# A fused attention and feed-forward kernel: the second norm turned behind the state sums, a mix in two halves, the last output in column halves

## The chip, the cores and the metric

The kernel runs on all 8 cores of one Trainium2 chip. Each core takes two of the 16 sequences and all weights; no core talks to another. The metric is device time in microseconds of the slowest core, the median over runs. Engines are named as in the profile: PE (TensorE), DVE (VectorE), ACT (ScalarE), POOL (GpSimd), SP (SyncE).

## What is computed

One transformer layer in float32 on x of 16 x 1024 x 256: `x = x + attn(ln(x))`, then `x = x + ffn(ln(x))`. Cut to what matters:

```python
phi_q, phi_k = elu(ln(x) @ W_q.T) + 1, elu(ln(x) @ W_k.T) + 1      # 16 heads of 16
y = (phi_q @ S_prefix + tril(phi_q @ phi_k.T) @ v) / denom          # linear attention, by chunks
x = x + y @ W_o.T
u = ln(x); u_prev = u shifted by one token
xr, xk = mu_r * u + (1 - mu_r) * u_prev, mu_k * u + (1 - mu_k) * u_prev
x = x + sigmoid(xr @ W_r.T) * (square(relu(xk @ W_k.T)) @ W_v.T)
```

S_prefix and the denominator's prefix are running sums over earlier chunks.

## The kernel before

A core's 2048 tokens are eight groups (MACROS) of two tiles of 128 tokens. Every engine has its own instruction list, written out by hand, and the engines meet at semaphores; an engine that waits holds up all that stands behind it on its list. Most products of the groups run in split form: each factor is a rounded high part plus a low rest, three products in place of one, so a projection of a group is a run of 12 products (`by_feature`, `by_token`). The low rests are DVE's (`rest_x`, `rest_xk`, `rest_xr`, `rest_act`, `rest_y`), the high parts ACT's (`round_x` and so on).

The start (weights turned on PE, groups 0 and 1) is written out, then a loop runs passes i = 2 to 7 on each engine. In pass i PE does, in this order: `queries(i)`, `attend(i-1, 0)`, `keys(i)`, `ffn_keys(i-2)`, `attend(i-1, 1)`, `values(i)`, `turn_y(i-1)`, `ffn_gate(i-2)`, `turn_keys(i)`, `project_out(i-1)`, `scores(i, 0)`, `state_products(i, 0)`, `turn_x(i+1)`, `ffn_values(i-2)`, `scores(i, 1)`, `turn_x2(i-1)`, `state_products(i, 1)`. Pass 2 is a little different: `turn_x2(0)` stands between its queries and `attend(1, 0)`. So a pass of the third group (group 2) is pass 2.

`scores`, `state_products` and `attend` use parts of the PE array (32x32, 128x32 and 128x64 in the profile's rows); projections and turnings (transposes) use all of it (128*128). `turn_x2(i-1)` (L1296) turns the second norm `xn2` into PSUM; ACT's `keep_x2T` (L540, L544) copies it to `x2T`; DVE's `time_shift` (L882) forms `shift`, `mix` (L893) forms `xk` and `xr`, each by two instructions, one for each half of the 256 features; ACT rounds them, DVE takes the rests `xk_lo` (L902) and `xr_lo` (L910), and `ffn_keys` (L1123, reading `xk_hi`) and `ffn_gate` need them on PE. `normalise` (L838 to L844) divides the attention sums. POOL's `run_state` (L383, L387) adds up the running sums and writes the masked states that `attend` reads.

Behind the loop the last group goes tile by tile: `turn_y_last`, `project_out_last`, `turn_x2_last`, `ffn_keys_last`, `ffn_gate_last`, `ffn_values_last` on PE, `gate_last` on DVE (L993 the gate, L998 the last sum), and an output DMA for each tile on SP. `ffn_keys(6)` stands there between the two turnings of `y`.

## Time and profile before

| | |
|---|---|
| median of 3 runs | 167.33 us (166.9 to 167.66) |
| the profiled execution | 167.37 us, span of its slowest core 165.6 us (all cores 164.6 to 165.6) |
| busy: PE, PE weight loads | 156.3 us (94%), 140.7 us (85%) |
| busy: DVE, ACT, POOL | 140.0 us (85%), 118.7 us (72%), 62.4 us (38%) |
| DMA | 6.51 MB, 12.7% of 16 engines' span on the kernel's queue |
| granted PE clock | 1.00 on all cores |
| chain that ended last, by engine | PE 63%, DVE 15%, issue 10%, DMA 5%, POOL 3% |

A busy share is an average over stages with different limits, so the page's totals say little of one edit. The views to read with it are the busy time by stretch, the timelines of single engines with the idle time ahead of an instruction (in brackets, with what ended it), and the DMA issues. An engine's matmuls overlap in the rows: the length of a step on PE is read from the start of its first row to the start of the next step's first row.

### The profile page before, as it was taken

The numbers are of one execution on the slowest core, as the hardware profiler recorded it, in microseconds if no ns is written. First come the engines' busy times: TensorE is split into PE (matmuls) and PEld (weight loads), VectorE is DVE, ScalarE is ACT, GpSimd is POOL, SyncE is SP. The second block draws the span as 40 slices with busy tenths as digits, with TensorE's granted clock in tenths as the row PEclk, the third lists the DMA queues.
The fourth block names the chain that finished last, engine by engine and source line by source line (L and its number), as shares of the span: only waits on it lengthen the run. The fifth ranks groups of instructions, "written<-read, shape, count | busy, mean of one in ns | idle before, by whom it ended". The sixth has DMA issues, their size and how long they took to land.

```text
span 165.6 us, 7412 instructions; the slowest of 8 cores (164.6 to 165.6 us)
## 1 busy us (share of the span) xinstructions
PE 156.3 (94%) x3140; PEld 140.7 (85%) x3140; DVE 140.0 (85%) x367; ACT 118.7 (72%) x300; POOL 62.4 (38%) x76
## 2 busy tenths in 40 slices
PE   5998999998799999999999999999999999989992
PEld 5997787787799799989998899989998999868881
DVE  5569988878999988998899889998899886899764
ACT  8754965785597776986889876978698679833350
POOL 5496267324071445153432346134605440410200
PEclk9999999999999999999999999999999999999999
DMA  4793000020000000130004000400010001101012
GB/s 133 171 283 111 4 4 4 6 65 2 4 0 4 4 6 0 57 79 4 0 6 131 4 0 0 116 21 4 4 63 6 4 0 33 39 4 65 0 34 97
DMA packets 6849, 6.51 MB, mean 39 GB/s; under 512 B 928, under 2 KB 6816, under 8 KB 6816
## 3 DMA queue, kind: packets, MB, share of 16 engines
q1 hardware_dynamic: 6816, 6.03, 12.7%
q8 instruction: 25, 0.41, 1.1%
q14 instruction: 8, 0.07, 0.1%
HBM read 3.93 MB, written 2.10 MB: 36 GB/s over the span
## 4 chain that ended last, share of the span: by engine, by line
PE 63%; DVE 15%; issue 10%; DMA 5%; POOL 3%; ACT 1%; SPq 1%; DVEq 0%; POOLq 0%
PE bank L1123 15%; PE bank L1132 12%; PE bank_scores L1227 5%; DMA x_sb<-in_L_attn_x_dram 5%; PE bank_kv L1206 4%; PE bank_y L1265 4%; PE bank_y L1253 4%; PE bank_y L1132 3%; PE bank L1296 2%; DVE phi_k L806 2%; PE bank L1190 2%; PE bank L1162 2%; PE bank L1277 1%; DVE stats L769 1%; PE bank L1140 1%
## 5 line engine op out<-in xcount | busy, mean ns | idle before, releaser
L522 ACT ACTIVATE v_pair<-bank 32x128 f32<-32x128 f32 x120 | 32.8, 273 | 2.7
L357 POOL TENSOR_TENSOR rstd<-ve,minus_half 128x2 f32<-128x2 f32 x15 | 12.5, 834 | 36.7 <-DVE ve L778 36.4
L364 POOL TENSOR_TENSOR q_par<-phi_q,par_mask 128x1024 f32<-128x1024 f32 x8 | 15.5, 1941 | 18.8 <-DVE xr_lo L910 17.4
L387 POOL TENSOR_TENSOR state<-kv_run,pair_mask 128x544 f32<-128x544 f32 x15 | 17.2, 1148 | 1.2
L515 ACT ACTIVATE v_state<-bank 32x512 f32<-32x512 f32 (+3 forms) x32 | 16.1, 576 | 1.9 <-PE bank L1132 1.8
L383 POOL TENSOR_TENSOR kv_run<-kv_raw,kv_run 128x136 f32<-128x136 f32 x13 | 7.0, 535 | 24.4 <-ACT kv_raw L502 15.1
L1123 PE MATMUL bank<-xT_hi,w_hi 128*128 128x256 f32 x64 | 14.3, 305 | 0.0
L1227 PE MATMUL bank_scores<-q_par,phi_k 32*32 32x64 f32 x1024 | 13.9, 222 | 0.2 <-issue 0.2
L1227 PEld LDWEIGHTS bank_scores<-q_par,phi_k 32*32 32x32 f32 x1024 | 11.2, 103 | 2.6 <-issue 0.7
L1123 PE MATMUL bank<-xT_hi,w_lo 128*128 128x256 f32 x64 | 12.8, 281 | 0.0
L1123 PE MATMUL bank<-xT_lo,w_hi 128*128 128x256 f32 x64 | 12.7, 280 | 0.0
L816 DVE TENSOR_TENSOR probs<-bank_scores,causal 128x512 f32<-128x512 f32 x16 | 11.0, 690 | 1.4 <-PE bank_scores L1227 1.3
L1253 PE MATMUL bank_y<-v_pair,probs 128*32 128x68 f32 x480 | 10.6, 226 | 1.1 <-DVE yn L844 0.8
L1206 PE MATMUL bank_kv<-v_state,k_par 128*32 128x68 f32 x512 | 10.9, 224 | 0.0
L1123 PEld LDWEIGHTS bank<-xT_hi,w_hi 128*128 128x128 f32 x64 | 9.7, 188 | 1.2
L1253 PEld LDWEIGHTS bank_y<-v_pair,probs 128*32 128x32 f32 x480 | 7.9, 109 | 3.3 <-issue 1.3
L1265 PE MATMUL bank_y<-state,q_par 128*64 128x68 f32 x232 | 10.4, 230 | 0.0
L1206 PEld LDWEIGHTS bank_kv<-v_state,k_par 128*32 128x32 f32 x512 | 8.2, 108 | 2.1 <-issue 1.2
L1123 PEld LDWEIGHTS bank<-xT_hi,w_lo 128*128 128x128 f32 x64 | 9.8, 188 | 0.0
L1123 PEld LDWEIGHTS bank<-xT_lo,w_hi 128*128 128x128 f32 x64 | 9.8, 188 | 0.0
L1265 PEld LDWEIGHTS bank_y<-state,q_par 128*64 128x64 f32 x232 | 8.3, 136 | 1.5
L532 ACT ACTIVATE yT_hi<-bank 128x512 fp32r<-128x512 f32 x7 | 4.2, 597 | 7.2 <-PE bank L1277 7.2
(195 smaller groups left out, 449.1 us busy)
## 6 DMA issues: line engine op xcount, KB each, us to landing
x_sb<-in_L_attn_x_dram SPq DMA_DIRECT2D x8, 256.0 KB, 4.1
out_dram<-out_sb SPq DMA_DIRECT2D x7, 256.0 KB, 2.2
w_nat<-in_L_attn_W_q_dram SPq DMA_DIRECT2D x1, 256.0 KB, 3.2
w_nat<-in_L_attn_W_k_dram SPq DMA_DIRECT2D x1, 256.0 KB, 6.5
w_nat<-in_L_attn_W_v_dram SPq DMA_DIRECT2D x1, 256.0 KB, 7.9
w_nat<-in_L_attn_W_o_dram SPq DMA_DIRECT2D x1, 256.0 KB, 8.4
w_nat<-in_L_ffn_W_r_dram SPq DMA_DIRECT2D x1, 256.0 KB, 8.6
w_nat<-in_L_ffn_W_k_dram SPq DMA_DIRECT2D x1, 256.0 KB, 8.8
```

Of the source, the lines that this page charges most:

```text
L357: g.tensor_tensor(out[:, :], ve[:, :], minus_half[:, :], ALU.pow).then_inc(signal, 1)
L364: g.tensor_tensor(q_par[:, m % 2].rearrange("p b g r q -> p (b g) r q"), phi_q[:, :, :].rearrange("p b (g q) -> p (b g) q", q=CHUNK).unsqu ...
L387: g.tensor_tensor(by_slot(n), wide(kv_run[:, n % 2]), slot_mask, ALU.mult).then_inc(state_ready, 1)
L515: a.activation(v_state[rows, m % 2, :, c, :, 0:DH], heads[rows], ACT.Copy).then_inc(v_ready, 1)
L522: a.activation(v_pair[key_rows(slot, c), m % 2, c].rearrange("p t b r s w -> p (t b) r s w")[:, :, :, slot, 0:DH], pairs[c * CHUNK:(c + 1) ...
L816: v.tensor_tensor(probs[:, t].rearrange("p l h b r q -> p l (h b r) q"), bank_scores[:, :, t * half:(t + 1) * half].rearrange("p l (g q) - ...
L1123: last = mm(ps[:, m], w[:, n, c, m * P:(m + 1) * P], o[:, c], start=j == 0, stop=j == len(parts) - 1)
L1132: last = mm(ps[:, t], o[:, c, t * P:(t + 1) * P], w[:, n, c], start=j == 0, stop=j == len(parts) - 1)
L1206: last = mm(ps_kv[32 * g:32 * g + 32, blk], k_par[:, m % 2, par, t, at:at + 32], heads[:, blk, g, par], start=blk == 0 and par == 0, stop= ...
L1227: last = mm(bank_scores[key_rows(slot, c), low, at:at + 2 * CHUNK], phi_k[rows, blk, first:first + CHUNK], q_par[rows, m % 2, blk, t * CHU ...
L1253: mm(ps_y[n][rows, g:g + SLOTS], probs[:, t, c % 2, c // 2, blk, par], v_pair[:, m % 2, c, t, blk, par], start=half == 0 and blk == 0, sto ...
L1265: last = mm(ps_y[n][2 * low * CHUNK:2 * (low + 1) * CHUNK, g:g + SLOTS], q_par[:, m % 2, blk, t * CHUNKS + c].rearrange("p r q -> p (r q)" ...
```

## The change

Four edits. **PE order:** in each pass `state_products(i, 1)` goes ahead of `turn_x2(i-1)`; in pass 2 `attend(1, 0)` goes ahead of `turn_x2(0)`. ACT's and DVE's lists follow: in the pass's end two of the last four pair copies go ahead of `keep_x2T`, and in pass 2 `keep_x2T(0)` goes behind `raw(2, ps_q ...)`, `normalise(1, 0)` ahead of `time_shift(0)`, `normalise(1, 1)` ahead of `f_low(1)`. **Mix:** the first half of `xr` is mixed at the end of the pass before, in front of `rest_xk`; the second half stays. **Group 7:** two pair copies of the last chunk go from ACT to DVE, with a semaphore of their own. **The end:** the products of `ffn_keys(6)` stand around `turn_y_last(1)` and start at the first half of `xk`; the second tile's values are multiplied, gated, added and stored in two halves of 128 columns, and the first tile's values and output go ahead of the second tile's gate.

```diff
@@ PSUM tiles of the last group
-        last_fo = [bank[1][:, 0:D], bank_scores[:, 0, 0:D]]
+        last_fo = [bank[1][:, 0:D]]
+        end_fo = [bank_scores[:, 0, 0:P], bank_scores[:, 1, 0:P]]
@@ sync
-            for t in range(TILES):
-                sp.wait_ge(out_ready, LAST + 1 + t)
-                sp.dma_start(out_m[LAST][:, t], out_sb[:, LAST % 2, t]).then_inc(out_stored[LAST % 2], 16)
+            sp.wait_ge(out_ready, LAST + 1)
+            sp.dma_start(out_m[LAST][:, 0], out_sb[:, LAST % 2, 0]).then_inc(out_stored[LAST % 2], 16)
+            for h in range(2):
+                at = slice(h * P, (h + 1) * P)
+                sp.wait_ge(out_ready, LAST + 2 + h)
+                sp.dma_start(out_m[LAST][:, 1, at], out_sb[:, LAST % 2, 1, at]).then_inc(out_stored[LAST % 2], 16)
@@ scalar
             values_for_pairs(1, (3,))
-            keep_x2T(0)
             for i in range(2, MACROS):
...
                 raw(i, ps_q, q_relu, q_exp, pe_q, phi_q_ready, q_raw_ready)
                 if i == 2:
+                    keep_x2T(0)
                     round_xk(0)
...
                     values_for_pairs(i, (2,))
+                    values_for_pairs(i, (3,), (0, 1))
                 else:
                     copy_sums(TILES * i)
-                    values_for_pairs(i, (1, 2, 3))
+                    values_for_pairs(i, (1, 2))
+                    act.wait_ge(v_last_ready, 2)
+                    values_for_pairs(i, (3,), (0, 1))
                 keep_x2T(i - 1)
                 if i < LAST:
-                    values_for_pairs(i, (3,))
+                    values_for_pairs(i, (3,), (2, 3))
@@ vector
+            def last_pairs(c, slots):
+
+                dve.wait_ge(v_ready, COPIES * LAST + CHUNKS)
+                pairs = ps_v.rearrange("p t (b s r d) -> p (t b) s r d", s=SLOTS, r=2, d=DH)
+                for slot in slots:
+                    v.tensor_copy(
...
+                        pairs[c * CHUNK:(c + 1) * CHUNK, :, slot]).then_inc(v_last_ready, 1)
...
-            def mix(m, mu, out, read, signal):
+            def mix(m, mu, out, read, signal, halves=range(KB)):
...
-                for c in range(KB):
+                for c in halves:
...
+            def gate_end():
+
+                dve.wait_ge(tanh_ready, LAST + 2)
+                for h in range(2):
+                    at = slice(h * P, (h + 1) * P)
+                    dve.wait_ge(pe_fo, LAST + 2 + h)
+                    v.scalar_tensor_tensor(out=gated[:, 1, at], in0=tanh_r[:, 1, at], scalar=1.0,
+                                           in1=end_fo[h], op0=ALU.add, op1=ALU.mult).then_inc(gated_ready, 1)
+                    dve.wait_ge(gated_ready, LAST + 2 + h)
+                    v.tensor_tensor(out_sb[:, LAST % 2, 1, at], gated[:, 1, at], x2[:, LAST % 2, 1, at],
+                                    ALU.add).then_inc(out_ready, 1)
...
             f_high(1)
+            normalise(1, 0)
             time_shift(0)
             mix(0, mu_k_sb, xk, xk_hi_ready, xk_ready)
+            mix(0, mu_r_sb, xr, xr_hi_ready, xr_ready, (0,))
             for i in range(2, MACROS):
-                normalise(i - 1, 0)
                 if i == 2:
                     rest_xk(0)
+                    normalise(1, 1)
                     f_low(1)
-                mix(i - 2, mu_r_sb, xr, xr_hi_ready, xr_ready)
+                else:
+                    normalise(i - 1, 0)
+                mix(i - 2, mu_r_sb, xr, xr_hi_ready, xr_ready, (1,))
                 feature_map(i, q_exp, q_relu, phi_q, q_raw_ready, (q_par_ready,), phi_q_ready)
-                if i == 2:
-                    normalise(1, 1)
                 rest_xr(i - 2)
...
                     residual(i - 3)
+                if i == LAST:
+                    last_pairs(3, (2, 3))
                 residual1(i - 1)
...
                 if i <= SPLIT:
+                    mix(i - 1, mu_r_sb, xr, xr_hi_ready, xr_ready, (0,))
                     rest_xk(i - 1)
...
-            for t in range(TILES):
-                gate_last(t)
+            gate_last(0)
+            gate_end()
@@ tensor
                     if t == 0 and half == 1 and m >= 1:
-                        pe.wait_ge(v_ready, COPIES * (m + 1))
+                        pe.wait_ge(v_ready, COPIES * (m + 1) - (2 if m == LAST else 0))
+                        if m == LAST:
+                            pe.wait_ge(v_last_ready, 2)
...
+            def ffn_values_end():
+
+                pe.wait_ge(act_k_ready, LAST + 2)
+                for h in range(2):
+                    for c in range(KB):
+                        last = mm(end_fo[h], act_k[:, c, P:2 * P], f_t[:, FV - FR, c, h * P:(h + 1) * P],
+                                  start=c == 0, stop=c == KB - 1)
+                    last.then_inc(pe_fo, 1)
...
                 queries(i)
+                attend(i - 1, 0)
                 if i == 2:
                     turn_x2(0)
-                attend(i - 1, 0)
...
                 scores(i, 1)
+                state_products(i, 1)
                 turn_x2(i - 1)
-                state_products(i, 1)
             attend(LAST, 0)
             attend(LAST, 1)
             turn_y_last(0)
-            ffn_keys(LAST - 1)
+            pe.wait_ge(xk_ready, KB * (LAST - 1) + 1)
+            mm(ps_fk[:, 0], f_t[:, FK - FR, 0, 0:P], xk[:, 0], start=True, stop=False)
+            pe.wait_ge(xk_ready, KB * LAST)
+            mm(ps_fk[:, 0], f_t[:, FK - FR, 1, 0:P], xk[:, 1], start=False, stop=True)
+            mm(ps_fk[:, 1], f_t[:, FK - FR, 0, P:2 * P], xk[:, 0], start=True, stop=False)
             turn_y_last(1)
+            mm(ps_fk[:, 1], f_t[:, FK - FR, 1, P:2 * P], xk[:, 1], start=False, stop=True).then_inc(pe_fk, 1)
...
             turn_x2_last(1)
-            for t in range(TILES):
-                ffn_keys_last(t)
-                ffn_gate_last(t)
-            for t in range(TILES):
-                ffn_values_last(t)
+            ffn_keys_last(0)
+            ffn_gate_last(0)
+            ffn_keys_last(1)
+            ffn_values_last(0)
+            ffn_gate_last(1)
+            ffn_values_end()
```

On PE, the end of pass 2 (`bank0<-ident,xn2` is `turn_x2(1)`, `bank_kv` the state products, `bank1<-xT_hi,w_hi` the first of twelve query products). Before:

```order
L1132 MATMUL bank2<-f_lo,act_hi 128x256 x2
L1132 MATMUL bank2<-f_hi,act_lo 128x256 x2
L1227 MATMUL bank_scores<-q_par,phi_k 32x64 x32
L1296 MATMUL bank0<-ident,xn2 128x128 x4
L1206 MATMUL bank_kv<-v_state,k_par 32x68 x16
L1123 MATMUL bank1<-xT_hi,w_hi 128x256 x2
```

Now:

```order
L1167 MATMUL bank2<-f_lo,act_hi 128x256 x2
L1167 MATMUL bank2<-f_hi,act_lo 128x256 x2
L1262 MATMUL bank_scores<-q_par,phi_k 32x64 x32
L1241 MATMUL bank_kv<-v_state,k_par 32x68 x16
L1333 MATMUL bank0<-ident,xn2 128x128 x4
L1158 MATMUL bank1<-xT_hi,w_hi 128x256 x2
```

The turning has gone behind the state products and stands right ahead of the queries. It is the same in every pass; in the last one `attend(7, 0)` follows it in place of queries.

On DVE, the start of pass 2 (`den`, `rden`, `yn` are one `normalise`). Before:

```order
L893 SCALAR_TENSOR_TENSOR xk<-shift,mu_k_sb,x2T 128x256 x2
L838 TENSOR_SCALAR den<-bank_y 128x16
L840 RECIPROCAL rden<-den 128x16
L844 TENSOR_TENSOR yn<-bank_y,rden 128x256
L902 TENSOR_TENSOR xk_lo<-xk,xk_hi 128x512
L751 TENSOR_TENSOR f_lo<-f_t,f_hi 128x512
L893 SCALAR_TENSOR_TENSOR xr<-shift,mu_r_sb,x2T 128x256 x2
L806 SCALAR_TENSOR_TENSOR phi_q<-q_exp,q_relu 128x512
L838 TENSOR_SCALAR den<-bank_y 128x16
L840 RECIPROCAL rden<-den 128x16
L844 TENSOR_TENSOR yn<-bank_y,rden 128x256
L910 TENSOR_TENSOR xr_lo<-xr,xr_hi 128x512
```

Now:

```order
L862 TENSOR_TENSOR yn<-bank_y,rden 128x256
L900 TENSOR_TENSOR shift<-x2T 128x512
L911 SCALAR_TENSOR_TENSOR xk<-shift,mu_k_sb,x2T 128x256 x2
L911 SCALAR_TENSOR_TENSOR xr<-shift,mu_r_sb,x2T 128x256
L920 TENSOR_TENSOR xk_lo<-xk,xk_hi 128x512
L856 TENSOR_SCALAR den<-bank_y 128x16
L858 RECIPROCAL rden<-den 128x16
L862 TENSOR_TENSOR yn<-bank_y,rden 128x256
L759 TENSOR_TENSOR f_lo<-f_t,f_hi 128x512
L911 SCALAR_TENSOR_TENSOR xr<-shift,mu_r_sb,x2T 128x256
L824 SCALAR_TENSOR_TENSOR phi_q<-q_exp,q_relu 128x512
L928 TENSOR_TENSOR xr_lo<-xr,xr_hi 128x512
```

The first `normalise` now ends ahead of `shift`, the second stands ahead of `f_lo`, and one half of `xr` stands on either side of them.

On PE, the last group from its first turning of `xn2`. Before:

```order
L1365 MATMUL bank1<-ident,xn2 128x128 x2
L1147 MATMUL bank_y<-f_t,act_k 128x256 x4
L1365 MATMUL bank_scores<-ident,xn2 128x128 x2
L1375 MATMUL bank3<-xk,f_t 128x128 x4
L1385 MATMUL bank0<-f_t,xr 128x256 x2
L1375 MATMUL bank_kv<-xk,f_t 128x128 x4
L1385 MATMUL bank2<-f_t,xr 128x256 x2
L1393 MATMUL bank1<-f_t,act_k 128x256 x2
L1393 MATMUL bank_scores<-f_t,act_k 128x256 x2
```

Now:

```order
L1402 MATMUL bank1<-ident,xn2 128x128 x2
L1182 MATMUL bank_y<-f_t,act_k 128x256 x4
L1402 MATMUL bank_scores<-ident,xn2 128x128 x2
L1412 MATMUL bank3<-xk,f_t 128x128 x4
L1422 MATMUL bank0<-f_t,xr 128x256 x2
L1412 MATMUL bank_kv<-xk,f_t 128x128 x4
L1430 MATMUL bank1<-f_t,act_k 128x256 x2
L1422 MATMUL bank2<-f_t,xr 128x256 x2
L1439 MATMUL bank_scores<-f_t,act_k 128x128 x4
```

The first tile's values (`bank1<-f_t,act_k`) moved ahead of the second tile's gate (`bank2<-f_t,xr`), and the second tile's values are four products of 128 columns in place of two of 256.

## Rows read from the trace of the kernel before

**Rows 1.** Busy time by stretch; columns: stretch, length, engines, clock, DMA share, GB/s.
```profile
38.00:56.37 18.37, 16.93 (x380) 15.09 (x377) 17.30 (x43) 13.80 (x35) 6.17 (x7) 1.00 0.01 3
...
74.23:92.06 17.83, 17.83 (x389) 16.41 (x389) 15.86 (x40) 14.50 (x40) 7.01 (x8) 1.00 0.12 33
```

**Rows 2.** Timeline, PE, pass 6: start, length, line, operation, count.
```profile
123.04 0.69 PE L1206 MATMUL bank_kv<-v_state,k_par 128*32 128x68 f32 x32
123.66 0.66 PE L1162 MATMUL bank<-ident,xn 128*128 128x128 f32 x4
124.07 0.48 PE L1132 MATMUL bank<-f_hi,act_hi 128*128 128x256 f32 x2
...
125.67 0.85 PE L1227 MATMUL bank_scores<-q_par,phi_k 32*32 32x64 f32 x64
126.45 0.66 PE L1296 MATMUL bank<-ident,xn 128*128 128x128 f32 x4
127.04 0.68 PE L1206 MATMUL bank_kv<-v_state,k_par 128*32 128x68 f32 x32
127.65 0.50 PE L1123 MATMUL bank<-xT_hi,w_hi 128*128 128x256 f32 x2
...
129.26 0.68 PE L1253 MATMUL bank_y<-v_pair,probs 128*32 128x68 f32 x32
...
132.00 0.40 PE L1123 MATMUL bank<-xk_hi,f_hi 128*128 128x256 f32 x2
```

**Rows 3.** Timeline, PE, end of pass 2; in brackets the idle time before.
```profile
54.01 0.85 PE L1227 MATMUL bank_scores<-q_par,phi_k 32*32 32x64 f32 x64
...
55.10 0.66 PE L1296 MATMUL bank<-ident,xn 128*128 128x128 f32 x4 [0.24 <-DVE xn L875]
```

**Rows 4.** Timeline, DVE and POOL, turn from pass 6 to 7.
```profile
126.93 1.11 POOL L387 TENSOR_TENSOR state<-kv_run,pair_mask 128x544 f32<-128x544 f32 x1
...
127.87 0.72 DVE L882 TENSOR_TENSOR shift<-x2T 128x512 f32<-128x512 f32 x1
...
130.21 0.69 DVE L902 TENSOR_TENSOR xk_lo<-xk,xk_hi 128x512 fp32r<-128x512 f32 x1 [0.70 <-ACT xk_hi L578]
```

**Rows 5.** Timeline, PE, POOL and DVE, start of pass 2.
```profile
37.58 0.66 PE L1296 MATMUL bank<-ident,xn 128*128 128x128 f32 x4 [0.61 <-DVE xn L875]
...
38.13 1.29 POOL L387 TENSOR_TENSOR state<-kv_run,pair_mask 128x544 f32<-128x544 f32 x1
...
38.99 0.98 DVE L882 TENSOR_TENSOR shift<-x2T 128x512 f32<-128x512 f32 x1 [0.54 <-ACT x2T L544]
...
40.81 0.17 DVE L838 TENSOR_SCALAR den<-bank_y 128x16 f32<-128x16 f32 x1
...
41.64 0.68 DVE L902 TENSOR_TENSOR xk_lo<-xk,xk_hi 128x512 fp32r<-128x512 f32 x1
...
45.06 0.68 DVE L910 TENSOR_TENSOR xr_lo<-xr,xr_hi 128x512 fp32r<-128x512 f32 x1
```

**Rows 6.** Timeline, PE and DVE, after the last pass.
```profile
148.61 1.99 PE L1140 MATMUL bank<-xk,f_t 128*128 128x256 f32 x8 [0.35 <-DVE xk L893]
...
150.42 0.68 DVE L936 TENSOR_TENSOR out_sb<-gated,x 128x512 f32<-128x512 f32 x1
...
151.27 0.42 DVE L942 TENSOR_TENSOR yT_lo<-bank,yT_hi 128x256 fp32r<-128x256 f32 x1 [0.17 <-ACT yT_hi L594]
```

**Rows 7.** Timeline, weight loads of PE, and DVE, the end.
```profile
159.59 0.73 PEld L1385 LDWEIGHTS bank<-f_t,xr 128*128 128x128 f32 x4 [0.15 <-DVE xr L983]
...
162.48 0.42 DVE L993 SCALAR_TENSOR_TENSOR gated<-tanh_r,bank_scores 128x256 f32<-128x256 f32 x1
162.94 0.42 DVE L998 TENSOR_TENSOR out_sb<-gated,x 128x256 f32<-128x256 f32 x1
```

**Rows 8.** DMA issues: tensors, queue, count, KB each, us to landing.
```profile
out_dram<-out_sb SPq DMA_DIRECT2D x7, 256.0 KB, 2.2
...
out_dram<-out_sb SPq DMA_DIRECT2D x2, 128.0 KB, 1.8
```

More of the change, by code:

```diff
@@ L193, in build @@
         mu_in = sem("mu_in")
+        v_last_ready = sem("v_last_ready")
         w_in = [sem(f"w_in{n}") for n in range(NW)]
@@ L326, in _ @@
                 sp.dma_start(out_m[m], out_sb[:, m % 2]).then_inc(out_stored[m % 2], 16)
-            for t in range(TILES):
-                sp.wait_ge(out_ready, LAST + 1 + t)
-                sp.dma_start(out_m[LAST][:, t], out_sb[:, LAST % 2, t]).then_inc(out_stored[LAST % 2], 16)
+            sp.wait_ge(out_ready, LAST + 1)
[4 more added lines that the diff above has]
+                sp.dma_start(out_m[LAST][:, 1, at], out_sb[:, LAST % 2, 1, at]).then_inc(out_stored[LAST % 2], 16)
             for n in range(2):
-                sp.wait_ge(out_stored[n], 16 * (MACROS // 2) + (16 if n == LAST % 2 else 0))
+                sp.wait_ge(out_stored[n], 16 * (MACROS // 2) + (32 if n == LAST % 2 else 0))
         @block.gpsimd
@@ L764, in first_pairs @@
                             pairs[c * CHUNK:(c + 1) * CHUNK, :, slot]).then_inc(v_ready, 1)
+            def last_pairs(c, slots):
[3 more added lines that the diff above has]
+                    v.tensor_copy(
+                        v_pair[key_rows(slot, c), LAST % 2, c].rearrange(
+                            "p t b r s w -> p (t b) r s w")[:, :, :, slot, 0:DH],
+                        pairs[c * CHUNK:(c + 1) * CHUNK, :, slot]).then_inc(v_last_ready, 1)
             def statistics(src, stats, signal):
@@ L1305, in ffn_keys @@
                 if live(m + 1):
-                    pe.wait_ge(v_ready, COPIES * (m + 2))
+                    pe.wait_ge(v_ready, COPIES * (m + 2) - (2 if m + 1 == LAST else 0))
                 if m == 0:
```

## The prediction

> **What bounds the kernel now.** I read the busy time by stretch first, to see which engine sets the pace where [rows 1]. In pass 4 PE is busy 17.83 of 17.83 us and DVE 15.86; in the stretch that holds pass 2 DVE is busy 17.30 of 18.37 and PE only 16.93. So from pass 3 on a gain has to take time out of PE's own list, while in pass 2 PE waits for DVE and moving PE's work there may bring nothing.
>
> Next PE's timeline where the turning stands [rows 2]. The state products take 0.62 behind scores (123.04 to 123.66) and 0.61 behind a turning (127.04 to 127.65). A run of twelve products takes 1.60 behind a turning (124.07 to 125.67) and 1.61 behind state products (127.65 to 129.26). But a turning takes 0.41 where whole-array products follow (123.66 to 124.07) and 0.59 where state products follow (126.45 to 127.04). The reader should see that the length of a step depends on its neighbour: going from whole-array work to parts of the array costs 0.18.
>
> Last, the end of pass 2 [rows 3] and the part behind the loop [rows 6, 7], where PE and DVE hand each short step to one another.
>
> **The turning behind the state sums, passes 3 to 6.** From the turning to the attention PE takes 0.59 + 0.61 + 1.61 = 2.81 now, and by the same rows 0.62 + 0.41 + 1.60 = 2.63 in the new order [rows 2]. That is 0.18 a pass, four times 0.72. It holds only if the later turning makes nobody late. It starts 0.62 later from the scores, so all that follows it on ACT and DVE does too. xk_lo ends at 130.21 + 0.69 = 130.90, which is 4.45 behind the turning's start at 126.45 [rows 2, 4]. In the new order the turning starts at 127.07 on this clock and xk_lo ends at 131.52; the products that read it would start at 132.00 - 0.18 = 131.82. The slack falls from 1.10 to 0.30, and stays positive. The first half of xr goes into time that DVE now spends waiting for ACT's rounding, 0.70 ahead of xk_lo [rows 4]. ACT's two pair copies that go ahead of its copy of the turned norm fill the time until the later turning; the two left behind it are due half an attention later. I cost both at nothing; without that cover a copy would delay xk_lo by its own length, and two of them would use up the slack.
>
> **The same edit at the end of pass 2 and of pass 7.** At the end of pass 2 PE also stalls. Scores start at 54.01 and take 0.78 (as 125.67 to 126.45), so PE was free at 54.79, and the turning starts at 55.10 because xn2 comes late [rows 2, 3]. The state products need nothing late and now fill this 0.31. With the 0.18 that gives 0.49. In pass 7 the turning ends up right ahead of the attention and adds a change of array use, 0.18 at most; but there DVE's list runs without a break from the last masking to the last key products, so I count nothing. Two pair copies go from ACT to DVE, in a gap where DVE waits for the projection.
>
> **Pass 2's new order.** The turning of xn2(0) started at 37.58 after 0.61 idle [rows 5]. Now the attention stands ahead of it. An attention takes 2.74 (129.26 to 132.00) less one run of twelve, so about 1.2 [rows 2]; half of it fills the idle time and the turning comes some 0.6 later. DVE's shift, released 1.41 behind the turning (37.58 to 38.99), comes 0.6 later too. In return the first normalise (40.81 to 41.64, 0.83 long) goes into the time ahead of the shift, of which 0.54 was idle [rows 5], and the shift is no longer held: it took 0.98 there against 0.72 in pass 6, and POOL's state write ran until 39.42 [rows 4, 5]. So DVE gains 0.83 + 0.26, loses 0.6 to the later turning and some 0.35 to the wait for the rounding of xk, which half an xr mix only partly fills, and perhaps 0.1 at xr_lo. xr_lo started at 45.06 [rows 5] and I expect it within 0.1 of that. PE gets its attention and keys earlier, but the values wait for ACT's relu, which now stands behind a later rounding of xr, so this is given back before the pass is half over. I take 0, with bounds of 0.6 either way (the turning's delay not made up at all, or all of the 0.61 idle time won).
>
> **Behind the loop.** ffn_keys(6) starts at 148.61 after 0.35 idle and holds up the second turning of y until all four products are done [rows 6]. Now it starts at the first half of xk, and the turning stands ahead of the fourth product, so it comes about 0.8 earlier. DVE, though, does the last sum of group 5 ahead of the rest of y: it starts at 150.42 and blocks for 0.61 (0.68 less the overlap with the next instruction), so the rest can start at 151.03 in place of 151.27 [rows 6]. Gain 0.24, which the projection, the norm and all products behind pass on. More would need an earlier DVE; less than nothing I exclude, since no step of the chain became longer.
>
> At the end the chain is a gate at 162.48 and a sum that ends at 162.94 + 0.42 = 163.36, 0.88 for 256 columns [rows 7]. For 512 columns the same sum takes 0.68 [rows 6], so 256 columns fewer save 0.26 and 128 columns should take 0.29. PE's wait of 0.15 ahead of the second gate's products [rows 7] goes too, since the first tile's values now stand there. If the second half's products end 0.15 earlier, its gate starts at 162.33 and its sum ends at 162.33 + 0.29 + 0.04 + 0.29 = 162.95; if DVE is kept by the first half, at about 163.1. I take a gain of 0.35; the bounds are -0.2 (both halves start together at 162.33, 1.24 for four short steps) and 0.41.
>
> The last transfer falls from 128 to 64 KB. 256 KB land in 2.2, 128 KB in 1.8 [rows 8]; along that line 64 KB would land in 1.6, and if the time hangs on the number of packets (128 rows either way) in 1.8. I take 0.1, between 0 and 0.2. SP issues one more DMA, between two sums, where it waits. [...]
>
> **Sum.** 0.72 + 0.49 + 0 + 0.24 + 0.35 + 0.10 = 1.90. The profiled execution took 167.37, so 165.47; the median shown is 167.33, 0.04 under it, which gives **165.4 us**, 1.1% faster. A measurement of this kernel can tell about 0.5%, 0.84 us, from no change.
>
> **Rivals.**
> *The change of array use isn't saved, or the slack of 0.30 isn't there.* Then passes 3 to 6 and the 0.18 of pass 2 bring nothing and 1.00 is left: 166.3. For it: the slack is a quarter of what it was, and other slacks shrink with it. Against: the two orders stand side by side in rows 2. Chance 0.15.
>
> *Pass 2 gets longer.* The turning's 0.6 isn't made up, and DVE, which is busy nearly all of that stretch, hands it to everyone: 1.30 is left, 166.0. For it: the second normalise now stands ahead of f_lo and xr. Against: the hold on the shift goes. Chance 0.15.
>
> *Slower: POOL holds the later shift.* The shift took 0.26 longer where it lay beside POOL's state write [rows 4, 5]. In pass 6 that write runs from 126.93 to 128.04 and the shift starts at 127.87; in the new order the shift starts at 128.49, 0.45 behind the write's end [rows 4]. If the write came later by more than 0.45 against PE, the shift could be held for up to 1.11; less the slack of 0.30 that stalls PE by 0.81 in each of passes 3 to 7, 4.05 in all, and against 1.90 the kernel ends 2.15 slower, at 169.5. Nothing moves the write in the lists, so 0.05. The Trainium skill (SBUF — State Buffer, Terms) says that DVE and GpSimd take a shared port pair in turn, held for a whole instruction; the 0.98 of the held shift [rows 5] agrees, as it ended 0.55 after the write did.
>
> *Nothing measurable.* Several of these together, or the end's halves bringing nothing: 166.6 to 168. Chance 0.10.
>
> **How the numbers follow.** Forecast 0.55 (164.7 to 165.9 by the bounds of its own terms); the two weaker gains 0.30; no change 0.10; slower 0.05. The low end takes the forecast with 0.6 from pass 2 and the best end: 164.7. The high end takes in both weaker gains and stops at 166.6; what lies beyond is the last two cases, some 0.15. Faster by over 0.5% means under 166.49: the forecast, and nearly all of the weaker gains, 0.82. Within 0.5%: 0.11. Slower: 0.07.
>
> **What would show it.** On PE, a pass from queries to queries of 17.65 in place of 17.83, the turning 0.41 long and queries right behind it, no idle time ahead of ffn_keys; queries(3) some 0.5 earlier than 56.30, with xr_lo of pass 2 near 45.06; the rest of y right behind DVE's sum; the last sum ending about 0.6 closer to the last key products of the loop. A stall on PE ahead of ffn_keys, a shift of over 0.9 in passes 3 to 6, or xr_lo at 45.6 would prove a rival right.

## The result, and the profile after

The changed kernel takes 165.62 us (median of 4 runs, 165.27 to 165.81) beside 167.46 for the kernel before on the same chip: ratio 0.9896, 95% interval 0.9879 to 0.9913. A second measurement gave 165.81 and 0.9884 (0.9848 to 0.9919). The forecast was 165.4. The profiled execution has a span of 164.0 us on its slowest core (162.9 to 164.0), 1.6 under that of before. PE is busy 155.5 us (95%), DVE 140.6 (86%), ACT 118.6 (72%), POOL 62.4 (38%).

Line numbers below are those of each kernel itself: in the changed one `turn_x2` is L1333, the state products L1241, whole-array products by feature L1158, by token L1167. The busy time by stretch, from queries to queries, passes 2 to 6 (columns: stretch, length, then the busy time of PE, PE's weight loads, DVE, ACT and POOL with counts, granted clock, DMA share, GB/s), after:

```profile
35.35:55.91 20.56, 18.57 (x397) 16.91 (x393) 18.59 (x50) 15.35 (x41) 6.72 (x8) 1.00 0.06 16
55.91:73.66 17.75, 17.75 (x391) 16.44 (x390) 15.78 (x40) 14.61 (x39) 6.98 (x8) 1.00 0.11 33
73.66:91.32 17.66, 17.66 (x391) 16.41 (x390) 15.82 (x40) 14.60 (x39) 7.05 (x8) 1.00 0.11 33
...
108.97:126.63 17.66, 17.66 (x391) 16.41 (x390) 15.83 (x40) 14.59 (x39) 7.22 (x8) 1.00 0.06 18
```

Passes 4 to 6 take 17.65 to 17.66, as forecast; pass 3 is 0.09 longer. PE is still busy without a break, so the 0.18 came out of its own list. PE at the end of pass 6, after, against [rows 2]:

```profile
124.83 0.85 PE L1262 MATMUL bank_scores<-q_par,phi_k 32*32 32x64 f32 x64
125.61 0.68 PE L1241 MATMUL bank_kv<-v_state,k_par 128*32 128x68 f32 x32
126.22 0.66 PE L1333 MATMUL bank<-ident,xn 128*128 128x128 f32 x4
126.63 0.49 PE L1158 MATMUL bank<-xT_hi,w_hi 128*128 128x256 f32 x2
...
130.98 0.40 PE L1158 MATMUL bank<-xk_hi,f_hi 128*128 128x256 f32 x2
```

From start to start the state products take 0.61 and the turning 0.41. The first products that read xk (130.98) start with no idle time ahead. What feeds them, on DVE and POOL:

```profile
127.64 0.69 DVE L900 TENSOR_TENSOR shift<-x2T 128x512 f32<-128x512 f32 x1 [0.64 <-ACT x2T L549]
...
129.16 0.48 DVE L911 SCALAR_TENSOR_TENSOR xr<-shift,mu_r_sb,x2T 128x256 f32<-128x256 f32 x1
129.95 0.69 DVE L920 TENSOR_TENSOR xk_lo<-xk,xk_hi 128x512 fp32r<-128x512 f32 x1 [0.30 <-ACT xk_hi L583]
...
131.38 1.04 DVE L911 SCALAR_TENSOR_TENSOR xr<-shift,mu_r_sb,x2T 128x256 f32<-128x256 f32 x1
```

```profile
126.08 1.11 POOL L392 TENSOR_TENSOR state<-kv_run,pair_mask 128x544 f32<-128x544 f32 x1
...
131.03 1.11 POOL L392 TENSOR_TENSOR state<-kv_run,pair_mask 128x544 f32<-128x544 f32 x1
```

xk_lo ends at 130.64, 0.34 ahead of the first products of xk (forecast 0.30). POOL's write ends at 127.19, 0.45 ahead of the shift, which takes 0.69: it is not held. The first half of xr lies in what was a wait of 0.70 ahead of xk_lo [rows 4]; 0.30 of it is left. The end of pass 2 on PE, after, against [rows 3]:

```profile
54.11 0.85 PE L1262 MATMUL bank_scores<-q_par,phi_k 32*32 32x64 f32 x64
54.89 0.68 PE L1241 MATMUL bank_kv<-v_state,k_par 128*32 128x68 f32 x32
55.50 0.65 PE L1333 MATMUL bank<-ident,xn 128*128 128x128 f32 x4
55.91 0.49 PE L1158 MATMUL bank<-xT_hi,w_hi 128*128 128x256 f32 x2
```

The stall of 0.31 is filled. queries(3) start at 55.91, 0.39 earlier than before, and as queries(2) started 0.06 later (35.35 against 35.29) the stretch is 0.45 shorter. The start of pass 2, PE's waits first, then DVE's, against [rows 5]:

```profile
42.67 0.50 PE L1158 MATMUL bank<-xk_hi,f_hi 128*128 128x256 f32 x2 [1.16 <-DVE xk_lo L920]
...
45.64 0.50 PE L1167 MATMUL bank<-w_hi,xT_hi 128*128 128x256 f32 x2 [0.83 <-ACT relu_k L555]
```

```profile
39.62 0.69 DVE L900 TENSOR_TENSOR shift<-x2T 128x512 f32<-128x512 f32 x1 [0.29 <-ACT x2T L549]
...
41.92 0.69 DVE L920 TENSOR_TENSOR xk_lo<-xk,xk_hi 128x512 fp32r<-128x512 f32 x1 [0.30 <-ACT xk_hi L583]
...
45.14 0.69 DVE L928 TENSOR_TENSOR xr_lo<-xr,xr_hi 128x512 fp32r<-128x512 f32 x1
```

The turning comes 0.62 later (38.20 against 37.58) and the shift 0.63 later; no longer beside POOL's write, which ends at 39.47, the shift takes 0.69 in place of 0.98. xr_lo starts at 45.14 (45.06 before): what PE wins by the earlier attention it stands idle for later, 1.16 and 0.83, where it stood idle 0.61, 0.79 and 0.41 before. Behind the loop, DVE and then PE, against [rows 6]:

```profile
147.62 0.25 DVE L858 RECIPROCAL rden<-den 128x16 f32<-128x16 f32 x1
148.05 0.42 DVE L862 TENSOR_TENSOR yn<-bank_kv,rden 128x256 f32<-128x256 f32 x1 [0.18 <-DVE rden L858]
...
149.51 0.68 DVE L954 TENSOR_TENSOR out_sb<-gated,x 128x512 f32<-128x512 f32 x1
150.11 0.42 DVE L960 TENSOR_TENSOR yT_lo<-bank,yT_hi 128x256 fp32r<-128x256 f32 x1
150.54 0.42 DVE L970 TENSOR_TENSOR x<-x_sb,bank_y 128x256 f32<-128x256 f32 x1
```

```profile
148.95 0.41 PE L1382 MATMUL bank<-ident,yn 128*128 128x128 f32 x2 [0.23 <-DVE yT_lo L960]
149.19 0.60 PE L1523 MATMUL bank<-xk,f_t 128*128 128x256 f32 x2
149.44 0.59 PE L1392 MATMUL bank_y<-w_hi,yT_hi 128*128 128x256 f32 x2
```

As forecast, the rest of y (150.11) starts right behind the sum of group 5, without its former wait for ACT. But from xk(6) (146.63 here, 147.68 before) to the first residual sum (150.54, 151.61) are 3.91 us where there were 3.93: the 0.24 did not arrive. Two rows say where it was lost. DVE stands idle 0.18 between two steps of its own normalise, where the usual distance leaves 0.04, and the fourth key product (149.19) stands ahead of the output projection, whose last products end at 150.50; so the residual sum starts 0.43 behind the rest of y where it started 0.34 behind it, a wait of 0.09. The end on DVE, against [rows 7], and the DMA issues, against [rows 8]:

```profile
160.84 0.29 DVE L1025 SCALAR_TENSOR_TENSOR gated<-tanh_r,bank_scores 128x128 f32<-128x128 f32 x1 [0.50 <-PE bank_scores L1439]
161.16 0.29 DVE L1028 TENSOR_TENSOR out_sb<-gated,x 128x128 f32<-128x128 f32 x1
161.37 0.28 DVE L1025 SCALAR_TENSOR_TENSOR gated<-tanh_r,bank_scores 128x128 f32<-128x128 f32 x1
161.68 0.29 DVE L1028 TENSOR_TENSOR out_sb<-gated,x 128x128 f32<-128x128 f32 x1
```

```profile
out_dram<-out_sb SPq DMA_DIRECT2D x1, 128.0 KB, 1.7
out_dram<-out_sb SPq DMA_DIRECT2D x2, 64.0 KB, 1.6
```

The last sum ends at 161.97. From there to the end of the span are 2.03 us, 2.24 before (165.6 less 163.36). The 1.60 of the two spans are made up so: 0.45 to queries(3), 0.63 in passes 3 to 6 (four times 0.18 less the 0.09 of pass 3), 0.02 behind the loop, 0.32 in the end, 0.21 in the last transfer and 0.03 in pass 7; 0.06 goes back for the later start.

### The profile page after: what moved, and what is told of

Read it like the earlier page. It is cut to its first block, busy times and chain, and to the rows that moved or that the text cites. A ratio compares the mean times of both kernels' runs of the same rounds, so it can differ in the third digit from the quotient of the medians.

```text
span 164.0 us, 7429 instructions; the slowest of 8 cores (162.9 to 164.0 us)
## 1 busy us (share of the span) xinstructions
PE 155.5 (95%) x3144; PEld 141.5 (86%) x3144; DVE 140.6 (86%) x371; ACT 118.6 (72%) x298; POOL 62.4 (38%) x76
## 3 DMA queue, kind: packets, MB, share of 16 engines
HBM read 3.93 MB, written 2.10 MB: 37 GB/s over the span
## 4 chain that ended last, share of the span: by engine, by line
PE 74%; DVE 11%; issue 8%; ACT 4%; POOL 2%; DVEq 0%; POOLq 0%
PE bank L1167 16%; PE bank L1158 15%; PE bank_scores L1262 7%; PE bank_y L1167 5%; PE bank_kv L1241 5%; PE bank_y L1302 4%; PE bank_y L1290 4%; PE bank_kv L1188 3%; PE bank L1197 3%; PE bank L1333 2%; PE bank L1225 2%; PE bank L1314 1%; DVE shift L900 1%; DVE xk L911 1%; POOL q_par L369 1%
## 5 line engine op out<-in xcount | busy, mean ns | idle before, releaser
L527 ACT ACTIVATE v_pair<-bank 32x128 f32<-32x128 f32 x118 | 32.2, 273 | 2.7
L362 POOL TENSOR_TENSOR rstd<-ve,minus_half 128x2 f32<-128x2 f32 x15 | 12.0, 799 | 35.6 <-DVE ve L796 35.5
L1158 PE MATMUL bank<-xT_hi,w_hi 128*128 128x256 f32 x64 | 14.3, 304 | 0.2 <-DVE xT_lo L816 0.2
L1158 PE MATMUL bank<-xT_hi,w_lo 128*128 128x256 f32 x64 | 12.8, 281 | 0.0
L1158 PE MATMUL bank<-xT_lo,w_hi 128*128 128x256 f32 x64 | 12.7, 280 | 0.0
L1241 PE MATMUL bank_kv<-v_state,k_par 128*32 128x68 f32 x512 | 10.9, 224 | 0.0
L1158 PEld LDWEIGHTS bank<-xT_hi,w_hi 128*128 128x128 f32 x64 | 9.7, 189 | 1.0 <-issue 0.3
L1158 PEld LDWEIGHTS bank<-xT_hi,w_lo 128*128 128x128 f32 x64 | 9.8, 189 | 0.0
L1158 PEld LDWEIGHTS bank<-xT_lo,w_hi 128*128 128x128 f32 x64 | 9.8, 188 | 0.0
L1241 PEld LDWEIGHTS bank_kv<-v_state,k_par 128*32 128x32 f32 x512 | 8.2, 108 | 1.6 <-issue 0.2
L911 DVE SCALAR_TENSOR_TENSOR xr<-shift,mu_r_sb,x2T 128x256 f32<-128x256 f32 x14 | 9.4, 680 | 0.0
```

The costliest lines, as they stand in the source:

```text
L362: g.tensor_tensor(out[:, :], ve[:, :], minus_half[:, :], ALU.pow).then_inc(signal, 1)
L527: a.activation(v_pair[key_rows(slot, c), m % 2, c].rearrange("p t b r s w -> p (t b) r s w")[:, :, :, slot, 0:DH], pairs[c * CHUNK:(c + 1) ...
L911: v.scalar_tensor_tensor(out=out[:, c], in0=shift[:, c], scalar=mu[:, c:c + 1], in1=x2T[:, m % 2, c, 0:MACRO], op0=ALU.mult, op1=ALU.add). ...
L1158: last = mm(ps[:, m], w[:, n, c, m * P:(m + 1) * P], o[:, c], start=j == 0, stop=j == len(parts) - 1)
L1241: last = mm(ps_kv[32 * g:32 * g + 32, blk], k_par[:, m % 2, par, t, at:at + 32], heads[:, blk, g, par], start=blk == 0 and par == 0, stop= ...
```

## The experiments

Cores of one program begin queries(2) at different times (34.27 to 35.35 in the changed kernel), and the time is that of the latest core. So beside the ratio the mean span of the eight cores is given where it says more (median over runs; before: 165.2, changed: 163.57 in its second measurement).

**The order alone**, on the kernel before:

```diff
                 scores(i, 1)
-                turn_x2(i - 1)
                 state_products(i, 1)
+                turn_x2(i - 1)
```

> The kernel before with the state sums ahead of the turning in every pass, and nothing else. Theory (the edits on ACT and DVE pay for the later turning): ACT's four pair copies stand behind its copy of the turned norm and end about 3.97 behind the scores' start, while the second half of the attention wants them at 3.70, so PE stalls 0.25 to 0.3 in each pass and the 0.18 is lost again; ratio 0.998 to 1.002, 167.1 to 167.8. Rival (the slack is ample and the order alone is the gain): no stall ahead of or within the attention, passes of 17.66, ratio 0.993.

168.51 us, ratio 1.0060 (1.0042 to 1.0079): slower, and by more than the theory had it; passes of 18.04 to 18.08. The later turning puts ACT's copy x2T later, and the four pair copies behind it are now late for the attention. PE, then ACT, in this kernel:

```profile
129.98 0.45 PE L1253 MATMUL bank_y<-v_pair,probs 128*32 128x68 f32 x16
130.60 0.44 PE L1253 MATMUL bank_y<-v_pair,probs 128*32 128x68 f32 x16 [0.18 <-ACT v_pair L522]
```

```profile
129.37 1.17 ACT L522 ACTIVATE v_pair<-bank 32x128 f32<-32x128 f32 x4
```

The attention breaks in two, queries and attention take 3.22 in place of 2.84, and the 0.18 saved turns into a loss of 0.2 a pass.

**Order and pair copies**: to the same kernel the split of the last chunk's copies is added.

```diff
                     values_for_pairs(i, (2,))
+                    values_for_pairs(i, (3,), (0, 1))
...
                 if i < LAST:
-                    values_for_pairs(i, (3,))
+                    values_for_pairs(i, (3,), (2, 3))
```

> As the order alone, but with two of the last four pair copies ahead of ACT's copy of the turned norm. Theory: the stall in the attention goes and the gain of the order comes out, ratio 0.993 to 0.995; if the mix of xr in one piece keeps ACT's relu too long, PE waits up to 0.1 a pass ahead of the values and the ratio is 0.996. Rival (the mix in halves is what frees the order): ratio 0.998 or more, with idle time on PE ahead of the products of xk or of the values in each pass.

167.67 us, ratio 1.0022 (1.0005 to 1.0040). My theory fell; the rival held. Passes are 17.97. The attention is whole again, but a wait stands further on. DVE, ACT and PE in this kernel:

```profile
96.50 1.44 DVE L894 SCALAR_TENSOR_TENSOR xr<-shift,mu_r_sb,x2T 128x256 f32<-128x256 f32 x2
```

```profile
97.97 0.63 ACT L571 ACTIVATE xr_hi<-xr 128x512 fp32r<-128x512 f32 x1 [0.60 <-DVE xr L894]
98.51 0.58 ACT L550 ACTIVATE relu_k<-bank 128x512 f32<-128x512 f32 x1
```

```profile
99.14 0.51 PE L1133 MATMUL bank<-w_hi,xT_hi 128*128 128x256 f32 x2 [0.23 <-ACT relu_k L550]
```

xr is mixed in one piece of 1.44 beside POOL's write, ACT's rounding of it waits 0.60, relu stands behind that on ACT's list, and PE's values wait for relu.

**Order, pair copies and halves**, and **the halves alone**. On the two kernels (order and pairs; before), the same edit (the new argument of `mix` is left out here):

```diff
-                mix(i - 2, mu_r_sb, xr, xr_hi_ready, xr_ready)
+                mix(i - 2, mu_r_sb, xr, xr_hi_ready, xr_ready, (0, 1) if i == 2 else (1,))
...
                 if i <= SPLIT:
+                    mix(i - 1, mu_r_sb, xr, xr_hi_ready, xr_ready, (0,))
                     rest_xk(i - 1)
```

> The kernel before with three parts of the change: state sums ahead of the turning, the pair copies of the last chunk in two pieces, and from the third pass on xr mixed in two halves, one on either side of the pass. Theory (the order pays only once ScalarE's copies and VectorE's mix make room for it): passes of 17.65 to 17.70 us, some 0.9 us off, ratio 0.9935 to 0.995. Rival (passes gain only together with the new second pass or the last group's reordering): ratio 0.998 to 1.002, passes above 17.80.

> The kernel before with xr mixed in two halves from the third pass on, and nothing else. Theory (the halves only make room; the order is what saves time): passes of 17.83 as before, ratio 0.999 to 1.001. Rival (the halves by themselves shorten the pass, by ending VectorE's long mix beside POOL): passes below 17.75, ratio under 0.997.

With all three 166.25 us, ratio 0.9909 (0.9875 to 0.9943), mean span 163.88. The halves alone: 167.35, 0.9982 (0.9956 to 1.0008), mean span 165.18, as before. The stretches of pass 4 with all three, then with the halves alone:

```profile
73.87:91.53 17.66, 17.66 (x392) 16.41 (x390) 15.84 (x40) 14.60 (x39) 7.04 (x8) 1.00 0.11 33
```

```profile
74.53:92.37 17.84, 17.84 (x396) 16.41 (x389) 15.86 (x40) 14.51 (x40) 7.03 (x8) 1.00 0.12 33
```

Both theories held in the passes. The first ratio is better than I had written, since the expectation left out the end of pass 2: from queries(2) to queries(7) this kernel takes 91.13 (35.70 to 126.83), and 92.34 with the halves alone (35.69 to 128.03). Of these 1.21, 0.49 lie in pass 2 and 0.72 in passes 3 to 6, the two terms of the prediction. So the ladder of mean spans is 165.2, order 166.08, pair copies 165.44, halves 163.88. In passes 3 to 6 the order pays only beside its two companions (18.06, 17.97, 17.65 a pass). At the end of pass 2 it pays by itself: queries(2) to queries(3) take 20.53 with the order alone, 21.01 before. The order with the halves but without the copies was not run.

**The turning back ahead of the state products in passes 3 to 6**, on the changed kernel:

```diff
-                state_products(i, 1)
-                turn_x2(i - 1)
+                if 3 <= i <= 6:
+                    turn_x2(i - 1)
+                    state_products(i, 1)
+                else:
+                    state_products(i, 1)
+                    turn_x2(i - 1)
```

> The changed kernel with the turning of the second norm ahead of the state sums again in passes 3 to 6 alone. Theory (a change of array use on PE costs 0.18 and one fewer is made): a pass goes from 17.67 back to 17.83 and the kernel is 0.6 to 0.7 us slower than the changed one, ratio to the kernel before about 0.9935. Rival (the order within a pass is worth nothing and the gain comes from the end of pass 2 and from behind the loop): passes stay at 17.67, ratio 0.990.

166.60 us, ratio 0.9955 (0.9940 to 0.9971). PE in this kernel:

```profile
90.87 0.66 PE L1333 MATMUL bank<-ident,xn 128*128 128x128 f32 x4
91.46 0.68 PE L1241 MATMUL bank_kv<-v_state,k_par 128*32 128x68 f32 x32
92.07 0.50 PE L1158 MATMUL bank<-xT_hi,w_hi 128*128 128x256 f32 x2
```

```profile
106.84 0.69 DVE L834 TENSOR_TENSOR probs<-bank_scores,causal 128x512 f32<-128x512 f32 x1 [0.26 <-issue]
```

0.59 and 0.61 in place of 0.61 and 0.41: the 0.18 is back, everything else being the changed kernel's. The passes take 17.91, 17.83, 17.96 and 17.83, which is 0.16 to 0.18 more in each and 0.13 on top in pass 5. So the kernel is 0.8 to 1.0 slower than the changed one, more than I had written. The 0.13 goes with a pause of DVE in that pass (second view): xn2 ends at 108.77 and the turning starts at 108.83, 0.92 behind the scores in place of 0.79. The changed kernel has the same pause, but there the state products stand ahead of the turning, as at the end of pass 2, and its pass 5 takes 17.65.

**Pass 2 begun as before**, the rest as changed (on each engine the lines of pass 2 put back):

```diff
                 queries(i)
-                attend(i - 1, 0)
                 if i == 2:
                     turn_x2(0)
+                attend(i - 1, 0)
```

> The changed kernel with the start of pass 2 as it was before: turning ahead of the attention, ACT's copy ahead of the queries' feature maps, both normalise steps where they stood, xr of group 0 in one piece. Theory (DVE sets the pace there, so the new order wins nothing): xr_lo of pass 2 within 0.1 of 45.1, ratio within 0.001 of the changed kernel's 0.9896. Rival (the attention in the idle time is worth part of the 0.61): 0.3 to 0.6 us slower, ratio 0.9915 to 0.993. Other rival (the new order costs): ratio 0.987.

165.38 us, ratio 0.9885 (0.9864 to 0.9907). It loses nothing, so the rival that the new place of the attention is worth 0.3 to 0.6 fell; xr_lo starts 9.76 behind queries(2), 9.79 in the changed kernel. That it wins can't be told from the ratios, whose intervals overlap, but the stretches show it, in two places: pass 3 is 0.09 shorter than the changed kernel's (17.65 or 17.66 on all cores, against 17.73 to 17.75), and the stretch behind the loop 0.14. DVE behind the loop in this kernel, on core 0:

```profile
146.54 0.25 DVE L858 RECIPROCAL rden<-den 128x16 f32<-128x16 f32 x1
146.83 0.42 DVE L862 TENSOR_TENSOR yn<-bank_kv,rden 128x256 f32<-128x256 f32 x1
...
148.89 0.42 DVE L960 TENSOR_TENSOR yT_lo<-bank,yT_hi 128x256 fp32r<-128x256 f32 x1
149.32 0.42 DVE L970 TENSOR_TENSOR x<-x_sb,bank_y 128x256 f32<-128x256 f32 x1
```

The pause ahead of yn is not there, and from xk(6) (145.55) to the residual sum are 3.77, 0.16 less than before the change. In the changed kernel DVE has three such pauses, on all eight cores; the third is the row at 148.05 above:

```profile
65.47 0.69 DVE L824 SCALAR_TENSOR_TENSOR phi_k<-k_exp,k_relu 128x512 f32<-128x512 f32 x1 [0.28 <-issue]
...
106.09 0.69 DVE L834 TENSOR_TENSOR probs<-bank_scores,causal 128x512 f32<-128x512 f32 x1 [0.26 <-issue]
```

All seven profiled kernels that begin pass 2 the new way show the three, and none of the seven that begin it as before.

**The key products whole**, ahead of the second turning of y, on the changed kernel:

```diff
-            pe.wait_ge(xk_ready, KB * (LAST - 1) + 1)
...
+            ffn_keys(LAST - 1)
             turn_y_last(1)
-            mm(ps_fk[:, 1], f_t[:, FK - FR, 1, P:2 * P], xk[:, 1], start=False, stop=True).then_inc(pe_fk, 1)
```

> The changed kernel with the four key products of group 6 as one step ahead of the second turning of y, as before. The prediction's step: 0.24 us slower than the changed kernel, ratio 0.9910. The trace of the changed kernel says otherwise (the first residual sum of the last group began only 0.04 earlier than the loop's gain explains): 0.0 to 0.1 slower, ratio 0.990.

166.00 us, ratio 0.9911 (0.9896 to 0.9926), mean span 163.56; from xk(6) to the residual sum 3.93. In the changed kernel the split is worth 0.02. With the products whole, the rest of y waits for ACT's yT_hi as before the change (it starts at 150.30, yT_hi ends at 150.27), which hides the pause; with the split, DVE is what is waited for and pays it.

**The sum of group 5 later.** The last group gets a buffer of its own for x2, so the sum need not stand ahead of its residuals; it goes between the two last norms, and the fourth key product goes behind the first output projection:

```diff
-            residual(LAST - 2)
             rest_y_last(1)
             residual1_last(0)
             residual1_last(1)
             normal2_last(0)
+            residual(LAST - 2)
             normal2_last(1)
...
-            mm(ps_fk[:, 1], f_t[:, FK - FR, 1, P:2 * P], xk[:, 1], start=False, stop=True).then_inc(pe_fk, 1)
             project_out_last(0)
+            mm(ps_fk[:, 1], f_t[:, FK - FR, 1, P:2 * P], xk[:, 1], start=False, stop=True).then_inc(pe_fk, 1)
```

> The changed kernel with a buffer of its own for the last group's x2, so that DVE's last sum of group 5 can stand between the two second norms, where DVE waits for POOL, and with the fourth key product behind the first projection. Theory (the rest of y waits for that sum on DVE, and the projection stands behind the fourth product on PE): the rest of y starts 0.3 earlier, the first residual sum 0.2 to 0.25 earlier, everything behind it with it, ratio 0.988 to 0.9885. Rival (PE's ffn_gate and the values of group 6 set the pace there): the sums move but the end doesn't, ratio 0.9896.

165.35 us, ratio 0.9874 (0.9860 to 0.9887), mean span 163.19. DVE in this kernel:

```profile
149.88 0.42 DVE L961 TENSOR_TENSOR yT_lo<-bank,yT_hi 128x256 fp32r<-128x256 f32 x1 [0.22 <-ACT yT_hi L600]
150.22 0.41 DVE L969 TENSOR_TENSOR x_end<-x_sb,bank_y 128x256 f32<-128x256 f32 x1
```

The residual sum now comes 0.34 behind the rest of y, with no wait for PE, and 3.53 behind xk(6) (146.69): 0.38 less than in the changed kernel, more than the 0.2 to 0.25 expected. By the rows 0.29 of it is the earlier rest of y (3.19 behind xk(6) in place of 3.48) and 0.09 the wait for the projection; the two edits were not run apart. So DVE's sum, more than PE's order, held this stretch.

**The end whole**, with PE's new order kept, and **one store for both halves**:

```diff
-            gate_end()
+            gate_last(1)
...
-            ffn_values_end()
+            ffn_values_last(1)
```

```diff
-            for h in range(2):
...
+            sp.wait_ge(out_ready, LAST + 3)
+            sp.dma_start(out_m[LAST][:, 1], out_sb[:, LAST % 2, 1]).then_inc(out_stored[LAST % 2], 16)
```

(The first also stores the tile whole.)

> The changed kernel with the second tile's values, gate, last sum and output in one piece again; the first tile's values still stand ahead of the second tile's gate. Theory (half-size steps of 0.29 in place of 0.42, and a smaller last transfer): the last sum ends 0.1 to 0.2 later and the transfer lands 0.1 to 0.2 later, 0.2 to 0.4 us slower than the changed kernel, ratio about 0.9915. Rival (the order of the first tile's values is the whole gain): ratio 0.9896.

> The changed kernel with gate and sum in halves, but one output transfer of 128 KB for the second tile. Theory (the time to landing falls with the bytes along the line 256 to 128 KB): lands in 1.8 in place of 1.6, 0.2 us slower, ratio 0.9908. Rival (fixed cost, one store or two makes no difference): ratio within 0.0003 of 0.9896, landing the same.

End whole: 165.96 us, ratio 0.9913 (0.9899 to 0.9927). One store: 166.15, 0.9918 (0.9905 to 0.9932); its 128 KB landed in 1.7, not 1.8. From the first residual sum to the end of the last sum are 11.75 before, 11.51 with the end whole, 11.43 as changed: PE's order brought 0.24 and the halves 0.08. From the last sum to the end of the span, on average over the cores, are 2.25 and 2.21 in these two, against 2.05 as changed and 2.04 in its second profile. All seven profiled kernels that end with one store of 128 KB have 2.21 to 2.25 there, and all seven with the split store 2.03 to 2.06. So the smaller last transfer is worth some 0.18; the halved gate without it shows nothing in the median.

**Both better parts**: the changed kernel with pass 2 begun as before and the later sum; and the changed kernel once more beside it.

> The changed kernel with the second pass begun as before the change, and behind the loop the residual sum of group 5 moved between the two last norms (with a buffer of its own for the last group) and the fourth key product behind the first output projection. Theory (two independent stretches, so the two gains add: 0.1 to 0.2 and 0.35 us): ratio 0.986 to 0.9875, some 0.4 us under the changed kernel of the same call. Rival (the second-pass part is worth nothing): the ratio is that of the later sum alone, 0.9874 to 0.988.

> The changed kernel itself, beside the others on the same chip. Both theories: 0.9885 to 0.991; the difference from the first measurement says how far ratios of different calls may be compared.

164.95 us (164.72 to 165.27), ratio 0.9836 (0.9797 to 0.9876), beside 165.81 for the changed kernel. Its mean span is 162.78, 0.79 under the changed kernel's. That is more than the 0.4 I had written: with the pause gone, the stretch from xk(6) (145.74 on core 0) to the residual sum (149.12) takes 3.38, 0.53 less than as changed, and pass 3 0.09 less. With 0.04 from pass 2's own length (20.52 against 20.56) this accounts for 0.66 of the 0.79; the rest I can't place. Behind the loop the two gains add: 0.14 and 0.38 apart, 0.53 together. It is the fastest of the kernels run.

## Why the prediction was right, and where it was wrong

*Passes 3 to 6 (0.72) and the end of pass 2 (0.49).* With order, copies and halves alone both came out as written, 0.72 and 0.49. In the changed kernel 0.63 and 0.45 arrived; the 0.09 of pass 3 goes with the pause at 65.47 (17.65 and 17.66 in two kernels without it), and 0.04 lies in pass 2's own length (20.56 against 20.52). Slack and POOL's margin came out as worked out (0.34 for 0.30; 0.45), so rival 1 and the slower rival fell. The Trainium skill (SBUF — State Buffer, Terms) says that DVE and GpSimd take a shared port pair in turn, held for a whole instruction. The trace agrees in the direction: the second half of xr, beside POOL's write, took 1.04 where the first took 0.48. It ended only 0.28 behind the write (132.42 against 132.14), though, and the held shift of [rows 5] 0.55 behind it, both less than these instructions take by themselves (0.48; 0.69 to 0.72); by these rows the hold ends ahead of the end of POOL's row, so the prediction's "agrees" was too strong.

*The companions "at nothing".* Right for the sum, but the cover they give was sized wrongly. I wrote that without the copies' cover xk_lo would be late. What became late was the attention, for the pair copies themselves, and then the values, for relu behind the rounding of xr. By mean span the copies brought 0.64 and the halves 1.56, where the order was to save 1.21: without them it had lost 0.88. Group 7's edit did bring nothing: from queries(7) to xk(6) are 20.03 before, 20.00 as changed, and 20.02 in the kernel with order, copies and halves, which leaves these copies on ACT.

*Pass 2's new order (0).* Right, and by the steps forecast: turning and shift 0.6 later, no hold on the shift, a wait of 0.30 for the rounding of xk (some 0.35 forecast), and xr_lo at its old time. So the rival of a longer pass 2 fell. Not foreseen: the three pauses of DVE that come with it go with 0.09 in pass 3 and 0.14 behind the loop.

*Behind the loop (0.24).* This step failed: 0.02. "Less than nothing I exclude, since no step of the chain became longer" held for the steps and not for what stands between them. The second turning of y came 0.44 earlier against xk(6), not 0.8, as it now waits for DVE's first rest of y, behind the pause. Without the pause the same split gives 0.16, and the other 0.09 is the residual sum's wait for the output projection behind the fourth key product, which I had not followed on PE's list.

*The end (0.35) and the transfer (0.10).* 0.32, and 0.21 in the two profiles above, 0.18 over all cores. The mechanism held, but most of the first is PE's order and little the halves: the four short steps take the 0.29 each that was read off, and the gate that the halves wait for is set by PE (0.50 ahead of the first). The transfer came out near the upper bound of its term. The Trainium skill (DMA: Bandwidth & Descriptors, Anatomy of one DMA) gives about 2.0 us as the fixed part of a transfer issued from GpSimd; if these stores on SP's queue behaved alike, this term would be 0. Here 64 KB landed in 1.6 and the split store was worth some 0.18: in this place, where one transfer ends the program, the measurement decides.

The misses (0.22 behind the loop, 0.13 in the passes, 0.03 in the end) less the 0.11 won by the transfer make 0.27; with the later start (0.06) less the 0.03 of pass 7 that is the 0.30 between the 1.90 of the sum and the 1.60 of the two spans. The forecast was 0.2 to 0.4 too fast, and that it was no further off is in part luck: a transfer taken at about half its worth made up for some of a step that brought next to nothing.

## What to carry to other kernels

When work is moved later on the engine that bounds, list every copy and rounding that stands behind it on the other engines' lists, and move these in the same edit: here the order by itself cost 0.9 us of span and with its two companions saved 1.3. A short step costs what its neighbours make it cost, so read step lengths from start to start in both neighbourhoods before moving one. Where two engines hand short steps to each other, follow both lists to the next meeting before crediting a removed wait.

## What was not expected of the hardware

DVE's pauses of 0.28, 0.26 and 0.18 us, for which the profile shows no releaser outside DVE, come at 65.47, 106.09 and 148.05, 41 to 42 us apart and at the same instructions on all eight cores. They depend on how pass 2 is written, though the instructions where they fall are the same in all these kernels. The trace holds one lead. Of its eight transfers of 8 KB on an instruction queue (q14), three begin at 66.14, 106.85 and 148.71, each 0.66 to 0.76 behind the start of a paused instruction. On all cores of the seven kernels with pauses one follows the first and the third by 0.63 to 0.97 and the second by 0.74 to 1.98. The kernel with pass 2 begun as before has three at about the same times (65.21, 106.12 and 147.67 on core 0) and no pause. So the pauses may be DVE's step into its next block of instructions, which shows only where nothing long covers it. That is a guess: no run shifted DVE's list by a single instruction to tell, and what the pauses are stays open. The start of queries(2) varies by 0.5 to 1.2 us between the cores of one run, and as the slowest core sets the time, edits under 0.3 us are read better from stretches of the trace than from medians.
